# A decoder layer on one core: context values made inside the first four recurrent units, two key tiles per bank

## The diff under test

The thirteen value tiles no longer stand ahead of the layer. They form seven groups (six pairs and one single tile), each in one bank, 6 or 7 by turns. In units 0 to 2 TensorE makes two pairs behind the R product, in unit 3 the last one. ScalarE copies the high halves out at the same place of its unit, behind the exponential of R and ahead of the interpolation; VectorE makes the low halves at the start of the unit after. A pair reuses its bank once the low half of the pair two before is out. `wo` products of channel tiles 0 and 1 now go together in chunk 0 as well, and the first waits for all values. The low half of the R weights is made behind the small readings of `m232`, `cvec` and the biases.

```diff
-V_BANKS = (5, 6, 7, 0, 4)
+KPAIRS = [range(t, min(t + 2, KT)) for t in range(0, KT, 2)]
...
+        def pair(p):
+
+            return ps[:, 6 + p % 2, 0:len(KPAIRS[p]) * C].rearrange("p (k n) -> p k n", n=C)
...
# ScalarE
-            for k in range(KT):
-                eng.wait_ge(S["v_ps"], k + 1)
-                eng.activation(vals[:, 0, k, 0:C], ps[:, V_BANKS[k % 5], 0:C], ACT.Copy, scale=1 / WS).then_inc(S["v_hi"], 1)
+            def values_high(p):
+                eng.wait_ge(S["v_ps"], p + 1)
+                tiles = KPAIRS[p]
+                eng.activation(vals[:, 0, tiles.start:tiles.stop, 0:C], pair(p), ACT.Copy, scale=1 / WS).then_inc(S["v_hi"], 1)
...
                     eng.activation(ps[:, r_bank(u)], ps[:, r_bank(u)], ACT.Exp, bias=NBR[:, c:c + 1], scale=-1 / PS).then_inc(S["er_out"], 1)
+                for p in range(2 * u, min(2 * u + 2, len(KPAIRS))):
+                    values_high(p)
...
# VectorE
-            weight_low(2, 0)
-            for k in range(KT):
-                eng.wait_ge(S["v_hi"], k + 1)
-                stt(vals[:, 1, k, 0:C], ps[:, V_BANKS[k % 5], 0:C], 1 / WS, vals[:, 0, k, 0:C], ALU.mult, ALU.subtract).then_inc(S["v_lo"], 1)
...
             ts(CB, ps[:, 2, 2:3], PS / 16.0, ALU.mult).then_inc(S["m_read"], 1)
+            weight_low(2, 0)
...
+            def values_low(p):
+                eng.wait_ge(S["v_hi"], p + 1)
+                at = slice(KPAIRS[p].start, KPAIRS[p].stop)
+                stt(vals[:, 1, at, 0:C], pair(p), 1 / WS, vals[:, 0, at, 0:C], ALU.mult, ALU.subtract).then_inc(S["v_lo"], 1)
...
                 s, vb = u % NS, v_bank(u)
+                for p in range(2 * u - 2, min(2 * u, len(KPAIRS))) if u else ():
+                    values_low(p)
...
# TensorE
-            for k in range(KT):
-                eng.wait_ge(S["kt_hi"], 3 * (k // 4) + 3)
...
-                mm(dst, parts[3], wvw[:, 1, 1], False, True).then_inc(S["v_ps"], 1)
+            def values(p):
+
+                bank = 6 + p % 2
+                if p >= 2:
+                    eng.wait_ge(S["v_lo"], p - 1)
+                for n, k in enumerate(KPAIRS[p]):
+                    parts = [keysT[:, b, k * P:(k + 1) * P] for b in range(4)]
+                    dst = ps[:, bank, n * C:(n + 1) * C]
+                    mm(dst, parts[0], wvw[:, 0, 0], True, False)
+                    mm(dst, parts[1], wvw[:, 0, 0], False, False)
+                    mm(dst, parts[0], wvw[:, 1, 0], False, False)
+                    mm(dst, parts[2], wvw[:, 0, 1], False, False)
+                    last = mm(dst, parts[3], wvw[:, 1, 1], False, True)
+                last.then_inc(S["v_ps"], 1)
...
# through_wo
+                if u == 0:
+                    eng.wait_ge(S["v_lo"], len(KPAIRS))
...
# ahead of unit 0
-            eng.wait_ge(S["v_lo"], KT)
+            eng.wait_ge(S["kt_hi"], 3 * KG)
+            eng.wait_ge(S["kt_lo"], 2 * KG)
             eng.wait_ge(S["m_read"], 2)
...
                 product(r_bank(u), 0, u, "r_ps", 3 * j + 1)
+                for p in range(2 * u, min(2 * u + 2, len(KPAIRS))):
+                    values(p)
                 v = u - LAG
-                if v >= CT and v % CT == 1:
+                if v >= 0 and v % CT == 1:
                     through_wo(v - 1)
-                if v >= 0 and (v < CT or v % CT):
+                if v >= 0 and v % CT:
                     through_wo(v)
```

More of the change, by code:

```diff
@@ L1258, in _ @@
                     last.then_inc(S["kt_ps"], 1)
-            eng.wait_ge(S["v_split"], 2)
-            eng.wait_ge(S["vb_ready"], 1)
-            eng.wait_ge(S["keys_one"], 4)
-            for k in range(KT):
-                eng.wait_ge(S["kt_hi"], 3 * (k // 4) + 3)
[L1265 to L1275, removed]
-                mm(dst, parts[3], wvw[:, 1, 1], False, True).then_inc(S["v_ps"], 1)
+            def values(p):
[11 more added lines that the diff above has]
+                last.then_inc(S["v_ps"], 1)
             def product(bank, i, u, done, need):
@@ L1348, in _ @@
             eng.wait_ge(S["ramp_made"], 1)
-            eng.wait_ge(S["v_lo"], KT)
+            eng.wait_ge(S["kt_hi"], 3 * KG)
+            eng.wait_ge(S["kt_lo"], 2 * KG)
             eng.wait_ge(S["m_read"], 2)
+            eng.wait_ge(S["v_split"], 2)
+            eng.wait_ge(S["vb_ready"], 1)
+            eng.wait_ge(S["keys_one"], 4)
             for u in range(NU):
```

## What the kernel has to compute

```python
def reference(x, ctx, ...):
    # recurrent layer
    K, V, R = interp(x, EPS_K) @ Wk.T + bk, interp(x, EPS_V) @ Wv.T + bv, interp(x, EPS_R) @ Wr.T + br
    e, eu = exp(clip(W + K, -20, 10)), exp(clip(U + K, -20, 10))
    A = shift(cumsum(e * V)) + eu * V
    B = shift(cumsum(e)) + eu
    x = layernorm(x + (sigmoid(R) * A / B) @ Wo.T + bo)
    # cross attention; v is what the change moves
    x1, x2 = ln(x) * g1 + b1, ln(ctx) * g2 + b2
    q, k, v = x1 @ Wq + bq, x2 @ Wk + bk, x2 @ Wv + bv
    x = layernorm(x + softmax(q @ k.T * 256 ** -0.5) @ v @ Wo + bo)
    # feed-forward: quantised product, depthwise conv, silu, quantised product
    return layernorm(x + ffn(x))
```

## Where the time went without the edit

| what | value |
|---|---|
| time, median of 3 runs | 593.99 us (592.26 to 594.98) |
| the profiled execution's own time | 595.13 us |
| its span | 593.3 us |
| PE (TensorE matmul) busy | 448.0 us, 76% |
| DVE (VectorE) busy | 485.2 us, 82% |
| ACT (ScalarE) busy | 306.9 us, 52% |
| POOL (GpSimd) busy | 269.8 us, 45% |
| mean granted TensorE clock | 0.893 of full speed |

### Profiler output for the unedited kernel

One profiled execution on the slowest core, in us unless ns is written; L12 is line 12 of the kernel. 1 busy time (PEld: TensorE's weight loads), 2 busy tenths in 40 slices (PEclk: granted clock), 3 DMA queues, 4 the chain that ended last, 5 costly groups with the idle time before them and its releaser, 6 DMA issues.

```text
span 593.3 us, 6920 instructions
## 1 busy us (share of the span) xinstructions
PE 448.0 (76%) x2357; PEld 262.6 (44%) x2357; DVE 485.2 (82%) x955; ACT 306.9 (52%) x446; POOL 269.8 (45%) x227
## 2 busy tenths in 40 slices
PE   0857988998989889998899986974998452622770
PEld 0636444545554445563456542531564331212660
DVE  3987787978999999997996897798688845998693
ACT  5444574566467546563555343521454323994664
POOL 6300589778678858552242334755222310005720
PEclk9996999999999999998999987985899865966695
DMA  8905000000010000142446436324232401000003
GB/s 240 337 0 178 2 1 0 2 1 0 0 38 0 1 0 2 35 142 58 94 96 114 89 86 128 59 58 94 58 59 57 86 9 36 0 0 0 2 29 114
DMA packets 84201, 34.19 MB, mean 58 GB/s; under 512 B 72641, under 2 KB 81986, under 8 KB 84165
## 3 DMA queue, kind: packets, MB, share of 16 engines
q1 hardware_dynamic: 84164, 33.74, 23.3%
HBM read 13.81 MB, written 2.10 MB: 27 GB/s over the span
## 4 chain that ended last, share of the span: by engine, by line
DVE 42%; PE 21%; ACT 13%; POOL 11%; issue 10%; DMA 2%; ACTq 0%; DVEq 0%; POOLq 0%
PE ps L1210 21%; DVE reg L738 15%; DVE reg L997 4%; POOL reg L433 3%; POOL reg L476 2%; DVE xres L735 2%; ACT reg L628 2%; DVE reg L735 2%; POOL reg L372 2%; DVE xres L738 2%; DVE stats L744 2%; ACT reg L504 2%; DMA reg<-reg 1%; DVE reg L910 1%; ACT xres L718 1%
## 5 line engine op out<-in xcount | busy, mean ns | idle before, releaser
L1210 PE MATMUL ps<-reg 128*128 128x512 f16 (+2 forms) x892 | 204.6, 388 | 21.2 <-ACT reg L602 8.9
L1210 PEld LDWEIGHTS ps<-reg 128*128 128x128 f16 (+2 forms) x892 | 114.7, 131 | 109.1 <-ACT reg L602 13.7
L461 POOL TENSOR_TENSOR reg<-reg 128x1601 f16<-128x1601 f32 x16 | 51.9, 3242 | 121.1 <-ACT reg L634 121.1
L1210 PE MATMUL ps<-keysT,reg 128*128 128x512 f16 (+2 forms) x320 | 79.5, 373 | 16.7 <-ACT reg L628 16.7
L1210 PE MATMUL ps<-vals,reg 128*128 128x257 f16 (+1 forms) x624 | 77.7, 284 | 8.3 <-DVE xres L738 8.3
L1210 PEld LDWEIGHTS ps<-vals,reg 128*128 128x128 f16 (+1 forms) x624 | 62.3, 101 | 22.0 <-issue 9.1
L628 ACT ACTIVATE reg<-ps,reg 128x512 f32<-128x512 f32 x64 | 32.8, 596 | 71.9 <-DVE reg L735 71.9
L402 POOL TENSOR_SCALAR reg<-reg 128x512 f32<-128x512 f32 x64 | 39.3, 615 | 51.0 <-ACT reg L585 45.4
L738 DVE SCALAR_TENSOR_TENSOR reg<-ps,ffc,reg 128x511 f32<-128x511 f32 (+2 forms) x56 | 45.7, 823 | 19.7 <-ACT reg L563 13.3
L1210 PE MATMUL ps<-reg,w1q 128*128 128x512 f16 (+1 forms) x160 | 35.5, 363 | 32.0 <-DMA reg<-reg 19.6
L1210 PEld LDWEIGHTS ps<-keysT,reg 128*128 128x128 f16 (+1 forms) x320 | 26.3, 102 | 72.7 <-issue 48.1
(11 more groups left out here) (157 smaller groups left out, 697.0 us busy)
## 6 DMA issues: line engine op xcount, KB each, us to landing
xres<-in_x SPq DMA_DIRECT2D x4, 512.0 KB, 5.7
out<-xres SPq DMA_DIRECT2D x4, 512.0 KB, 2.9
reg<-in_xw SPq DMA_DIRECT2D x1, 1280.0 KB, 7.6
xres<-in_ctx SPq DMA_DIRECT2D x1, 1152.0 KB
reg<-in_xT SPq DMA_DIRECT2D x2, 514.0 KB, 8.6
reg<-in_xT SPq DMA_DIRECT2D x2, 513.0 KB, 3.9
reg<-in_WkT SPq DMA_DIRECT2D x1, 1024.0 KB, 7.8
reg<-in_WvT SPq DMA_DIRECT2D x1, 1024.0 KB, 9.9
```

Source lines behind the costliest of these rows:

```text
L461: eng.tensor_tensor(p16[:, b, 1, 0:TK], p32[:, b], p16[:, b, 0, 0:TK], ALU.subtract).then_inc(S["p_lo"], 1)
L1210: return eng.matmul(out_, lhsT, rhs, start=start, stop=stop, skip_group_check=loose)
```

## On the chip

Run time went up by 1.3%.

The changed kernel takes 601.35 us (median of 4 runs, 599.52 to 602.18) against 593.12 us before: a ratio of 1.013, with a 95% interval of 1.0092 to 1.0168. It is slower by 1.3%, and above the top of the forecast range. Its profiled execution took 599.52 us itself, the least of its four runs, with a span of 597.7 us, so it is 4.4 us behind that of before.

A forecast was written before the change was run, and what follows sets the result against it. Bound by a chain, not one engine: 9.8 us removed, less 2.5 (clock) and 4.4 (pairs), left 2.9 us of gain; queue order made that 2.7 us late. So 594.0 + 2.7, less about 0.4: 596.3 us, range 591.5 to 599.5.

The forecast's parts named there:

- The head start: Before unit 0: its first product no longer waits for the thirteen value tiles and starts near 51.0 instead of 60.81, 9.8 us removed.
- TensorE's clock in unit 0: Unit 0: the first K and V products now run at the lower clock level, about 2.5 us more.
- Each pair of units 0 and 1: Units 0 and 1: each pair costs TensorE 2 x 0.54 us, so each unit gets 2.2 us longer, 4.4 us together.
- The queue of ScalarE: ScalarE waits for pairs' banks before interpolating; the rounding of the interpolation moves from 79.16 to about 81.9, 2.7 us later.
- VectorE's gating of unit 1: VectorE, unit 1: gating put at about 80.2 instead of 81.4, only 1.2 us earlier; pair 4's low half follows it (80.9).
- Units 2 to 4 are a closed loop there: Units 2 to 4: the 2.7 us delay stays to the end, 594.0 + 2.7, less about 0.4 for what slack absorbs.
- The strongest way to the other side: Clock high from first product, pairs 4 to 6 find VectorE ahead: 2.9 and part of 2.5 us survive, near 590.5 us.

## Looking back

### Why the prediction was wrong

The main cause, 5.8 of the 8.2 us by which the kernel became slower: the first product with `wo`, in unit 4 of the recurrent layer, now waits for the low half of the last value tile. VectorE makes that half only at the start of its unit 4 (89.85 us), though its input is there at 80.31 and VectorE is idle for 4.25 us in between. TensorE takes its products in order, so it stands for 5.89 us with K of unit 5 behind the wait, and then goes on at the lower clock (0.52 granted in 90 to 95 us, 1.00 before the change). That puts the layer back by 5.82 us between units 4 and 5; the other 1.04 us that the layer lost were lost by unit 3. With this one low half made in unit 3 the step is gone (from VectorE's second scan of unit 4 to that of unit 5 it takes 6.57 us, 6.55 before the change and 12.37 with it), and the kernel takes 596.17 us, level with the one before, at a ratio of 1.0016 (0.9993 to 1.0038) instead of 1.013. With the values left ahead of the layer and such a wait alone put in, 5.31 us are lost at the same place, and the kernel takes 598.94 us beside 594.98.

The prediction said 596.3 us (591.5 to 599.5), no clear change or slightly slower; the kernel took 601.35. Point by point:

- The head start, said to be 9.8 us (first product at 51.0 instead of 60.81), was 9.6: it started at 51.19. Right.
- TensorE's clock in unit 0 was said to cost 2.5 us. In the trace of the changed kernel it cost 1.26: from the first product to the first exponential it took 2.81 us (51.19 to 54.00) instead of 1.55 (60.81 to 62.36). The granted clock was 0.50 from 51 to 52.5 us and 1.00 from 54 on, so only about the first product ran at the lower level. The mechanism was right; the size was twice that of this trace, but it isn't a fixed one. From the first product to the second scan of unit 0 the changed kernel took 7.51 us, and three kernels that are alike up to there took 7.56, 8.90 and 8.09, against 6.22 before: 1.3 to 2.7 us of cost, with 2.5 among them. Nor is the kernel before always free of it: with the values ahead of the layer and the `wo` wait put in, the same stretch took 7.76 us.
- Each pair of units 0 and 1 was said to cost TensorE 1.08 us, 2.2 a unit and 4.4 in both. The first exponential of a unit, 8.36 us early in unit 0, was 6.15 early in unit 1 and 3.97 in unit 2: 2.2 a unit. Right.
- The queue of ScalarE, where the interpolation stands behind the high halves and these behind a free bank, was said to make the first rounding of the interpolation 2.7 us late. It was 1.05 us late (80.21 instead of 79.16). The mechanism holds: with the high halves behind the interpolation, and the last low half made in unit 3, units 0 to 4 take 3.28 us less, and the kernel is faster than before, at 0.9931. The size was off by 1.7 us, and so was VectorE's gating of unit 1 (which makes the input of its `wo` product), the work that the last pair waits behind: put at 80.2 us, it was done at 78.51 (81.40 before). The clock's term explains 1.24 of it, since a delay of unit 0 is carried on whole: in three traces in which unit 0 came at different times, it was 36.94 us from its second scan to that of unit 4.
- The step that failed is the last one: "Units 2 to 4 are a closed loop there, so it stays to the end: 594.0 + 2.7". The loop, in which each unit waits for the one before it, did hold its delay, +1.04 us in units 3 and 4 alike, but the sum stopped there. The diff also makes the first `wo` product wait for all values, and the prediction took the low halves only as what frees a bank, and never followed the last one to this reader. The wait was put at nothing; it costs 5.82 us, more than any other cost of the change.
- The strongest way to the other side, said to be pairs 4 to 6 finding VectorE ahead, near 590.5 us, doesn't happen by itself. It takes the two moves of order named above, which gave 592.25 us beside 594.98, 2.7 us less.

How the 5.82 us divide: with TensorE given 24 products of 512 columns during the wait, whose results nothing reads, the granted clock was 1.00 behind it and the step fell to 3.59 us. So 2.23 us are the clock's in the trace; the time fell from 601.35 to 599.51 us, which bears out the sign but is too rough for the size. The Trainium skill, page "TensorE: Matmul & The Clock Gate", section "Part 1: The HAM clock gate (the "warmup" mystery)", says that the array is throttled by default and that activity is what lifts it, with two levels, 1.2 and 2.4 GHz. This trace agrees: half the clock behind the idle 5.89 us, the full one where the same time was filled with work. The same page, under the step "LDWEIGHTS" of "Step-by-step: what each phase is for", says that weight loads may be pulled ahead while matmuls stay in the order of the program. The trace agrees: no product of unit 5 starts in the 5.89 us.

What isn't settled: the layer alone explains 6.9 of the 8.2 us between the medians, and in the profiled pair the changed kernel makes up 2.5 us behind it, in the attention and the last part, where nothing was changed. From the start of the last unit's second scan to the end of the span it took 331.9 us before and 329.4 in the changed kernel, but 331.3 with the low half made early, where the code behind the layer is that of the changed kernel; six traces lie between 329.4 and 332.3. So 2.5 us is of the size by which traces differ there, and why they differ stays open. The interval of the ratio (5.5 to 10.0 us at 593.12) holds 6.9.

### What to carry to other kernels

When work is moved into a running loop, follow its last result to every reader, and ask at each what stands behind that reader in the same queue; a result that is wanted far later may have been given a nearer reader by the change itself. Put each moved piece in its engine's queue where the trace shows that engine idle, not at a round place such as the start of the next unit: here one VectorE instruction of 0.42 us, moved by one unit, was worth 5.8 us in the trace. An idle stretch of TensorE has to be charged with the lower clock behind it as well, here 2.2 us on top of 3.6.

### What the runs showed of the hardware

The moment at which TensorE's clock rises in unit 0 isn't fixed by the program. Four traces are of kernels that are alike up to there: the changed one, and those with the last low half early, with the high halves behind the interpolation as well, and with the empty products. In this order, the granted clock from 52.5 to 54 us was 0.55, 0.99, 0.50 and 0.50, and that from 54 to 56 us 1.00, 1.00, 0.70 and 0.76. The first product started at 49.80 us in the second and at 49.77 in the third, so its start isn't what makes the difference. From the first exponential to the second scan of unit 0 it took 4.70, 4.74, 6.08 and 5.27 us. So one trace tells a cost of this kind to within some 1.4 us only, and a step inside a trace is to be read from differences between two of its own units.

Nor does the program fix whether it falls. In two traces with the values ahead of the layer, before the change and with the `wo` wait alone put in, TensorE stood idle for 2.48 us ahead of unit 0. From 62 to 64 us the granted clock was 1.00 in the first and 0.50 in the second.
